# Queries of an attention kernel produced directly in the transposed layout, with the loop over heads written out

### What is the reference?

```python
c_q = hidden_states @ w_q_down                                  # 192 wide
q_nope = (c_q @ w_q_up_nope).reshape(b, s, H, DN)               # H = 32, DN = 128
q_rope = (c_q @ w_q_up_rope).reshape(b, s, H, DR)               # DR = 64
c_kv = hidden_states @ w_kv_down                                # 64 wide
q_rope, k_rope = _apply_rope(q_rope), _apply_rope(k_rope)
q_lat = jnp.einsum('bhsd,hdr->bhsr', q_nope, wuk)               # 64 wide
scores = q_lat . c_kv + q_rope . k_rope, scaled, causal mask
probs = jax.nn.softmax(scores, axis=-1)
out_lat = jnp.einsum('bhst,btr->bhsr', probs, c_kv)
out = (out_lat . wuv, heads side by side) @ w_out
```

### What does the change do?

Each query is made already transposed: the weights of one head are the stationary side, and all 512 tokens move. There is one bank for each head of the pair. VectorE multiplies the whole bank by a table whose first 64 rows are one and the others the cosine, and then multiplies the two rotary halves, 32 partitions each, by the sine, written with the halves swapped. GpSimd adds, ScalarE makes the high part, and GpSimd now makes the low part. TensorE's query transposes and ScalarE's latent copies are gone. The first pair of a sequence is made in four parts. The hardware loop inside attention is replaced by Python's, so all 16 pairs are written out; the loop over sequences stays.

```diff
-        def attention(b, slot_work, tail):
-            for u in range(BODY):
-                slot_work(0, u)
-            with loop(b[1], 1, BODIES - 1) as g:
-                for u in range(BODY):
+        def attention(slot_work, tail):
+            for g in range(BODIES):
+                for u in range(BODY + (tail if g == BODIES - 1 else 0)):
                     slot_work(g, u)
-            for u in range(BODY + tail):
-                slot_work(BODIES - 1, u)
+        EARLY, LATE = slice(0, 3 * P), slice(3 * P, S)
+        FIRST_PARTS = ((0, EARLY), (1, EARLY), (0, LATE), (1, LATE))
+        def q_index(b, n, head):
+            return 34 * b + 2 + 2 * n + head
...
-                def halves(b, n, half):
-                    m = 32 * b + 2 * n + half
-                    pool.wait_ge(q_rot_set, m + 1)
-                    rot = q_tok[:, :, :, KVL:HD].rearrange("p t h (k f) -> p (t h) k f", k=2)
-                    nc.gpsimd.tensor_tensor(rot, rot, q_sin[:, :, ::-1, :], ALU.add).then_inc(q_tok_set, 1)
+                def q_sum(m, head, par, cols=slice(0, S)):
+                    pool.wait_ge(q_rot_set, m + 1)
+                    q, turned = q_sums[par][64:P, head, cols], q_turned[par][64:P, head, cols]
+                    nc.gpsimd.tensor_tensor(q, q, turned, ALU.add).then_inc(q_sum_set, 1)
+                    pool.wait_ge(q_sum_set, m + 1)
+                def qT_low(m, head, par, cols=slice(0, S)):
+                    pool.wait_ge(qT_hi_set, m + 1)
+                    nc.gpsimd.tensor_tensor(qT_lo[par][:, head, cols], q_sums[par][:, head, cols],
+                                            f32(qT_hi[par][:, head, cols]), ALU.subtract).then_inc(qT_lo_set, 1)
...
                 def attend(b):
                     def work(g, u):
-                        if u % UNITS in (0, 2) and within(g, u, UNITS * LAST_PAIR - 1):
-                            halves(b, BODY_PAIRS * g + u // UNITS + 1, (u % UNITS) // 2)
+                        k, p = u % UNITS, u // UNITS
+                        if k < 4 and within(g, u, UNITS * LAST_PAIR - 1):
+                            m = q_index(b, BODY_PAIRS * g + p + 1, k // 2)
+                            if k % 2:
+                                qT_low(m, k // 2, (p + 1) % 2)
+                            else:
+                                if known(g, u, 1):
+                                    pool.wait_ge(prob_scaled, 80 * b + BODY * g + u)
+                                else:
+                                    pool.wait_ge(qT_lo_set, m)
+                                q_sum(m, k // 2, (p + 1) % 2)
                         if within(g, u, SLOTS - 1):
...
-                def q_products(b, n, half, opening):
...
-                    cols = [w[:, bass.ds(2 * n, 2), :].rearrange("p h r -> p (h r)") for w in (wq1_hi, wq1_lo, wq2)]
-                    for tt in range(2):
-                        rows = slice((2 * half + tt) * P, (2 * half + tt + 1) * P)
-                        parts = ((cq_hi[:, 0, rows], cols[0]), (cq_hi[:, 0, rows], cols[1]), (cq_lo[:, 0, rows], cols[0]),
-                                 (cq_hi[:, 1, rows], cols[2]), (cq_lo[:, 1, rows], cols[2]))
-                        for j, (c, w) in enumerate(parts):
-                            last = nc.tensor.matmul(q_ps[:, tt * 256:(tt + 1) * 256], c, w, start=(j == 0), stop=(j == 4))
+                def q_products(m, n, head, cols=slice(0, S), bank_free=True):
+                    if bank_free:
+                        pe.wait_ge(q_rot_set, m - 1)
+                    hi, lo, rest = (w[:, 2 * n + head, :]
+                                    for w in (wq1_hi, wq1_lo, wq2))
+                    parts = ((hi, cq_hi[:, 0, cols]), (lo, cq_hi[:, 0, cols]), (hi, cq_lo[:, 0, cols]),
+                             (rest, cq_hi[:, 1, cols]), (rest, cq_lo[:, 1, cols]))
+                    for j, (w, c) in enumerate(parts):
+                        last = nc.tensor.matmul(qT_ps[head][:, cols], w, c, start=(j == 0), stop=(j == 4))
                     last.then_inc(q_done, 1)
-                def q_transposes(b, n, half, opening):
...
-                    for h in range(2):
-                        for tt in range(2):
-                            last = nc.tensor.transpose(qT_ps[:, (2 * h + tt) * P:(2 * h + tt + 1) * P],
-                                                       q_tok[:, tt, h, :], ident[:])
-                    last.then_inc(qT_done, 1)
                 def scores(b, g, u):
-                    if u % UNITS == 0:
-                        pe.wait_ge(qT_hi_set, 2 * pair + 2)
-                        pe.wait_ge(qT_lo_set, 2 * pair + 2)
+                    if u % UNITS < 2:
+                        pe.wait_ge(qT_lo_set, q_index(b, BODY_PAIRS * g + u // UNITS, u % UNITS) + 1)
...
-                def q_latent(b, n, half):
...
-                    nc.scalar.activation(q_tok[:, :, :, 0:KVL].rearrange("p t h r -> p (t h) r"),
-                                         q_ps.rearrange("p (a r) -> p a r", r=HD)[:, :, 0:KVL],
-                                         ACT.Copy).then_inc(q_lat_set, 1)
...
+                def qT_high(m, head, par, cols=slice(0, S)):
+                    act.wait_ge(q_sum_set, m + 1)
+                    nc.scalar.activation(qT_hi[par][:, head, cols], q_sums[par][:, head, cols],
+                                         ACT.Copy).then_inc(qT_hi_set, 1)
...
-                def q_rotary(b, n, half):
...
-                    for tt in range(2):
...
-                        nc.vector.tensor_tensor(q_tok[:, tt, :, KVL:HD].rearrange("p h (k f) -> p h k f", k=2), q,
-                                                cos_sb[:, t, :].unsqueeze(1).unsqueeze(1).broadcast_to([P, 2, 2, HALF]),
-                                                ALU.mult)
-                        last = nc.vector.tensor_tensor(q_sin[:, 2 * tt:2 * tt + 2, :, :], q,
-                                                       sin_sb[:, t, :, :].unsqueeze(1).broadcast_to([P, 2, 2, HALF]),
-                                                       ALU.mult)
...
-                def qT_low(b, n, half, par):
...
-                    nc.vector.tensor_tensor(qT_lo[par][:, :, at], qT_ps.rearrange("p (h q) -> p h q", h=2),
-                                            f32(qT_hi[par][:, :, at]), ALU.subtract).then_inc(qT_lo_set, 1)
+                def q_rotary(m, head, par, cols=slice(0, S)):
+                    dve.wait_ge(q_done, m + 1)
+                    bank = qT_ps[head]
+                    q, turned = q_sums[par][:, head, cols], q_turned[par][:, head, cols]
+                    nc.vector.tensor_tensor(q, bank[:, cols], cosT[:, cols], ALU.mult)
+                    nc.vector.tensor_tensor(turned[64:96, :], bank[96:P, cols], sinT[96:P, cols], ALU.mult)
+                    nc.vector.tensor_tensor(turned[96:P, :], bank[64:96, cols], sinT[64:96, cols],
+                                            ALU.mult).then_inc(q_rot_set, 1)
```

More of the change, by code:

```diff
@@ L101, in rope_tables @@
     sin = np.sin(angle).astype(f).reshape(ST, P, HALF).transpose(1, 0, 2)
-    return np.ascontiguousarray(cos), np.ascontiguousarray(np.stack([sin, -sin], axis=2))
+    cosT = np.cos(angle).astype(f).T
+    sinT = np.sin(angle).astype(f).T
+    return (np.ascontiguousarray(cos), np.ascontiguousarray(np.stack([sin, -sin], axis=2)),
+            np.ascontiguousarray(cosT), np.ascontiguousarray(np.concatenate([sinT, -sinT], axis=0)))
 def build(nc, hidden, w_q_down, w_q_up_nope, w_q_up_rope, w_kv_down, w_k_rope, w_uk, w_uv, w_out,
           W_base, b_base, lora_A, lora_B, router_W, router_b, domain_prior, active,
-          rope_cos, rope_sin, out):
+          rope_cos, rope_sin, rope_cosT, rope_sinT, out):
     with ExitStack() as ctx:
@@ L200, in build @@
         assert after_staging <= after_outputs[0]
[L201 to L205, removed]
         stats = place("stats", [P, ST, 6], F32, after_outputs)
@@ L212, in build @@
         uv_nat = [place(f"uv_nat{i}", [P, 2, KVL], F32, after_outputs) for i in range(SLOTS_OUT)]
-        assert after_outputs[0] <= after_scores[0]
+        cosT = place("cosT", [P, S], F32, after_outputs)
+        sinT = place("sinT", [P, S], F32, after_outputs)
+        after_scores, turned_home = [after_outputs[0]], [after_outputs[0]]
+        qT_hi = [place(f"qT_hi{i}", [P, 2, S], F32R, after_outputs) for i in range(2)]
+        qT_lo = [place(f"qT_lo{i}", [P, 2, S], F32R, after_outputs) for i in range(2)]
+        q_turned = [place(f"q_turned{i}", [P, 2, S], F32, turned_home) for i in range(2)]
+        q_sums = [place(f"q_sums{i}", [P, 2, S], F32, turned_home) for i in range(2)]
         fold_staging = [after_scores[0]]
@@ L222, in build @@
         score_ps, probT_ps = X, Z
-        o_ps, out_ps, q_ps, qT_ps = Y[0][:, 0, :], Y[0][:, 1, :], Y[1][:, 0, :], Y[1][:, 1, :]
+        o_ps, out_ps, qT_ps = Y[0][:, 0, :], Y[0][:, 1, :], (Y[1][:, 0, :], Y[1][:, 1, :])
         weights_ps = (Z[0], Y[1][:, 1, :])
@@ L295, in build @@
```

(122 more changed lines are left out.)

4 lines of the change are left out of this document (removed).

### What does the profiler show before the change?

The page is one execution under the profiler, slowest core; times in us unless marked ns, Lnnn a source line. Parts: engine busy times, 40 slices in busy tenths (PEclk is TensorE's granted clock), DMA queues, the critical chain, the costliest instruction groups (busy, mean ns, idle before and its releaser), DMA issues.

```text
span 1306.3 us, 27806 instructions
## 1 busy us (share of the span) xinstructions
PE 1196.5 (92%) x8424; PEld 1007.7 (77%) x8424; DVE 849.7 (65%) x3281; ACT 639.9 (49%) x1818; POOL 510.1 (39%) x798
## 2 busy tenths in 40 slices
PE   5988999999896999999988799999979789999996
PEld 4657788887695788888777688888869678888876
DVE  4756666665774666666666566666667566666755
ACT  3645555555133555555413455555522465555541
POOL 1405444444212544454312354544521254444531
PEclk9999999999898999999989899999999999999998
DMA  8630000000100000000100000000010000000000
GB/s 260 203 117 2 1 1 0 0 2 2 33 33 3 2 1 1 0 1 2 34 31 3 3 2 1 1 0 2 2 33 33 1 1 2 1 0 0 3 1 33
DMA packets 21487, 27.64 MB, mean 21 GB/s; under 512 B 10198, under 2 KB 11990, under 8 KB 20730
## 3 DMA queue, kind: packets, MB, share of 16 engines
q1 hardware_dynamic: 19002, 21.45, 5.3%
q10 hardware_dynamic: 2368, 4.72, 1.1%
HBM read 21.97 MB, written 4.19 MB: 20 GB/s over the span
## 4 chain that ended last, share of the span: by engine, by line
PE 72%; issue 13%; DVE 9%; ACT 2%; POOL 2%; SPq 1%; DMA 1%; POOLq 0%; DVEq 0%; ACTq 0%
PE Y L893 13%; PE Y L867 10%; PE XZ L852 9%; PE Y L801 9%; PE XZ L831 5%; PE XZ L833 5%; PE XZ L832 5%; PE Y L581 4%; PE XZ L581 3%; PE Y L813 3%; PE XZ L560 1%; DVE qT_lo L1444 1%; DVE stats L1144 1%; DVE small L1496 1%; DVE XZ L1496 1%
## 5 line engine op out<-in xcount | busy, mean ns | idle before, releaser
L541 POOL TENSOR_TENSOR prob<-prob,small 128x512 f32<-128x512 f32 (+3 forms) x512 | 360.6, 720 | 440.1 <-DVE small L1451 439.4
L1496 DVE CUSTOM_DVE_ANT_0 XZ<-XZ,mask 128x512 f32<-128x512 f32 (+3 forms) x512 | 244.3, 508 | 289.1 <-issue 285.6
L1116 ACT ACTIVATE prob<-XZ,small 128x512 f32<-128x512 f32 (+3 forms) x512 | 266.6, 525 | 290.9 <-DVE small L1496 290.9
L831 PE MATMUL XZ<-kT_hi,qT_hi 128*128 128x512 f32 (+3 forms) x512 | 186.2, 364 | 25.0 <-DVE qT_lo L1444 14.9
L852 PE MATMUL XZ<-ident,prob 128*128 128x128 f32 x1280 | 195.5, 275 | 0.2
L833 PE MATMUL XZ<-kT_hi,qT_lo 128*128 128x512 f32 (+3 forms) x512 | 166.9, 326 | 0.0
L832 PE MATMUL XZ<-kT_lo,qT_hi 128*128 128x512 f32 (+3 forms) x512 | 166.1, 324 | 0.0
L852 PEld LDWEIGHTS XZ<-ident,prob 128*128 128x128 f32 x1280 | 147.6, 140 | 21.1 <-POOL prob L541 7.4
L867 PE MATMUL Y<-probT,ckv 128*64 128x384 f32 (+2 forms) x1280 | 152.3, 384 | 8.6 <-ACT probT L366 8.0
L366 ACT ACTIVATE probT<-XZ 128x512 f32<-128x512 f32 x192 | 114.6, 597 | 86.1 <-PE XZ L852 83.8
L485 POOL TENSOR_TENSOR q_tok<-q_tok,q_sin 128x256 f32<-128x256 f32 x128 | 93.4, 730 | 131.3 <-DVE q_sin L1436 130.8
(11 more groups left out here) (200 smaller groups left out, 2500.9 us busy)
## 6 DMA issues: line engine op xcount, KB each, us to landing
wout_nat<-in_L_attn_w_out_dram SPq DMA_DIRECT2D x16, 512.0 KB, 4.3
out_dram<-x_sb SPq DMA_DIRECT2D x16, 256.0 KB, 2.0
x_next<-_attn_hidden_states_dram SPq DMA_DIRECT2D x12, 256.0 KB, 3.1
wbase_nat<-in_L_ffn_W_base_dram ACTq DMA_DIRECT2D x1, 1024.0 KB, 5.5
x_sb<-_attn_hidden_states_dram ACTq DMA_DIRECT2D x4, 256.0 KB, 7.1
nope_a<-_L_attn_w_q_up_nope_dram ACTq DMA_DIRECT2D x1, 1024.0 KB, 6.2
rope_a<-_L_attn_w_q_up_rope_dram SPq DMA_DIRECT2D x1, 1024.0 KB, 10.2
rope_bb<-_L_attn_w_q_up_rope_dram SPq DMA_DIRECT2D x2, 512.0 KB, 12.9
```

The lines of the kernel that those rows point to most:

```text
L541: last = nc.gpsimd.tensor_tensor(prob[u % RING][:, c:c + w], prob[u % RING][:, c:c + w], inv_sum[:, u % RING, m:m + 1].broadcast_to([P, w] ...
L831: nc.tensor.matmul(bank[:, c:c + w], high, kT_hi[:, 0:w], start=True, stop=False)
L1116: last = nc.scalar.activation(prob[u % RING][:, c:c + w], score_ps[u % 2][:, c:c + w], ACT.Exp, bias=neg_max[:, u % RING, m:m + 1], scale= ...
L1496: last = nc.vector.tensor_tensor_reduce(bank, bank, mask[:, S - w:S], -1.0, HIGHEST, ALU.add, ALU.min, neg_max[:, u % RING, m:m + 1])
```

### How long did it take before?

| | |
|---|---|
| time, median of 3 | 1309.1 us |
| the profiled execution | 1308.28 us, span 1306.3 us, granted clock 0.978 |
| TensorE busy | 1196.5 us, 92% |
| VectorE busy | 849.7 us, 65% |
| ScalarE busy | 639.9 us, 49% |
| GpSimd busy | 510.1 us, 39% |
| chain that ended last | PE 72%, issue 13%, DVE 9%, ACT 2%, POOL 2% |

### What happened to the run time?

New time over old: 0.9729, so faster.

The changed kernel takes 1273.9 us (1273.2 to 1274.9), the kernel before, run beside it, 1309.1 us: a ratio of 0.9729, interval 0.9714 to 0.9744. That is 35 us less, where 69 were forecast, and outside the range.

A forecast was written before the change was run, and what follows sets the result against it. TensorE was taken to set the pace inside attention. Transposes 53, waits 12 and loop 8 sum to 73 us less, which makes 1236 us; 4 us added for new waits gives 1240 us, range 1222 to 1264.

The forecast's parts named there:

- the others fit into what is left: Steady pair of heads: GpSimd at about 10.9 us and VectorE at 10.4 to 11 us fit into 13.9 us.
- The term of the transposes: TensorE inside attention: query transposes go, two groups of 0.44 us in a pair, over 60 pairs 53 us.
- The loop's term: Attention loop: writing it out removes twelve edges, where scores wait on issue (9.9 us); 8 us taken as gain.
- The term of 12 us: TensorE's waits: transposes for GpSimd, 18.8 us, and scores for the low part, 14.9 us, go in part; 12 us gained.
- some new waits are likely; I add 4 us: Longer chain from rotary over GpSimd and ScalarE, ahead of the scaling of probabilities: new waits, 4 us added.
- the chain over GpSimd and ScalarE to the scaling of probabilities: From rotary over GpSimd, ScalarE and GpSimd again: gets longer, stands ahead of the scaling; 4 us for new waits.
- VectorE's load over the pair: VectorE in a steady pair: about 10.1 us becomes some 10.4 to 11 us, which fits.
- The size of the rotary operations: VectorE's rotary of queries: six operations on 512 elements in a pair, estimated at 0.6 us.
- worst case: GpSimd's low part waits for ScalarE, delays scaling over 1 us in 60 pairs: 1320 us; chance of slower 0.05.

### Why was the prediction half right?

**What bounds.** The forecast was that TensorE sets the pace of a pair of heads and that time taken from it is time gained. TensorE did set it before, 14.78 us busy of 14.80. After the change it is busy 13.55 of 14.25 us. The first part was right, "the others fit into what is left" was not.

**The term of the transposes, 53 us, was right in kind and too small.** TensorE's transposes of queries are gone, and 0.88 us were to leave each of 60 pairs. With ScalarE's copy moved ahead of the exponential, so that nothing holds TensorE, a pair takes 13.63 us against 14.75 in the kernel before: 1.12 us, or 67 us in 60 pairs. The transposes are 0.88 of it; the products with 512 columns moving take 1.16 and 1.19 us where two groups of ten matmuls took 1.19 and 1.25, another 0.09. The rest is not told apart.

**The loop's term, 8 us, was right in size and read from the wrong rows.** The kernel before with the loop alone written out measured 9 us less (ratio 0.9916, 0.9894 to 0.9938). But the 9.9 us in which scores waited on "issue" do not lie at the twelve edges: 3.22 and 3.16 us of them stand ahead of the first scores of the second and third sequence, and the other 3.6 us, in the last sequence, stayed with the loop written out. That the number came is in part luck.

**The term of 12 us, from waits of 34 us for GpSimd and for the low part of the queries, did not come.** The query transposes' wait for GpSimd, 18.8 us, is gone; 7.4 us of it lay inside attention. There the scores waited 11.9 us for the low part (nine times 1.32 us) and now wait 1.7. In the openings the first scores now wait 9.5 us for it, and the first products of queries have a new wait of 15.1 us, by the profile for the low part of the keys; the low part of the compressed queries, which they read, is signalled together with it. With 10.8 us of new waits for scaled probabilities and for the exponential, 34 us of waits became 37. The three stretches between attention stages went from 224.2 to 226.0 us; a part of this can be the lower clock there (0.91 to 0.93 instead of 0.93 to 0.95), which no run told apart. In the openings the chain now runs through GpSimd six times ahead of the first scores, sum and low part of the first two parts at 1.00 us each and of the third at 0.46 us each, with ScalarE between them.

**The step that failed is "some new waits are likely; I add 4 us".** This term was mis-sized: the wait of the product with the values for ScalarE's copy of the transposed probabilities grew from 8.0 to 48.0 us, by 40 us instead of 4. This is the main cause of the missing half, and it is shown: with that copy ahead of the exponential in ScalarE's order, and all work left in, the kernel took 1225.1 us instead of 1273.9, and the wait is gone from the trace. The terms as the runs show them, 67 us from the steady pair and 9 from the loop less 40 from this wait, make 36 us, where 35 were measured; the other waits, 34 us before and 37 after, nearly cancel.

**The mechanism behind it was looked for in the wrong place.** The prediction named the chain over GpSimd and ScalarE to the scaling of probabilities. TensorE's transposes wait 4.8 us in all for the scaling, and with 2.1 us of GpSimd's work taken out of each pair the kernel took 1271.7 us, hardly less. The chain that binds is VectorE in slots 0 to 2: output addition, maximum, low part of the attention output, three rotary operations, maximum, copy, addition, maximum, with no pause, then ScalarE's exponential, and only then the copy. The prediction summed VectorE's load over the pair (10.4 to 11 us) and found that it fits into 13.9 us. Measured are 11.25 us; it fits, and VectorE is idle 3 us of the pair, nearly all of it in slots 3 and 4. But where the load lies decides: with one of the two sine multiplications taken out of slot 0 the kernel took 1244.0 us, and with the like one of the other head taken out of slot 2 it took 1275.9 us.

**Why the gain was lost just there.** From the end of an output to the product with the values the kernel before took 8.80 us (479.51 to 488.31), with a copy that ended about as TensorE got there. VectorE had 1.2 us of pauses in that stretch. The change takes one group of transposes (0.44 us) out of it for TensorE and makes the rotary in it 1.3 us longer for VectorE (0.88 to 2.2 us), which uses the pauses up, while the low part of the queries, which VectorE lost, lay behind the maximum of slot 2, not ahead of it. So the stretch still takes 8.74 us (465.24 to 473.98), 0.06 less, and most of what the pair gained, 14.75 to 14.27, came from slots 3 and 4.

**The size of the rotary operations.** They were estimated at 0.6 us for 512 elements. They last 0.68 to 0.70 us, and start 0.69, 0.71 and 0.82 us apart, while the operation ahead of them, of 0.67 us, is followed after 0.59 us. Each sine multiplication starts only when the operation ahead of it has ended; it reads another group of 32 partitions than that one did. The Trainium skill, in "VectorE: DVE Perf Modes", section "Two Vector instructions with no wait between them", says that an instruction with an operand that starts in another such group than the operand of the one ahead is held until every earlier one has finished. The trace agrees, with starts 0.69 and 0.71 us apart.

**Two sums of the prediction do not come out.** With its own terms, 10.07 us less two of 0.67 and eight of 0.28, plus six of 0.6, VectorE's load is 10.1 us, below the 10.4 to 11 us that it gave. The eight old operations started 0.20 us apart and so freed less than eight times 0.28 us. And its worst case, 1 us lost against 0.88 gained in each of 60 pairs, makes 1316 us, or 1308 with the loop's 8 us; for 1320 the loss has to be 1.06 or 1.20 us.

### What carries over to other kernels?

When work leaves the bounding engine, a chain that was just as long as its work can become the bound. Before the change, look for those places where the engine arrives at about the same time as its operand, and ask what stands ahead of that operand's producer in its own program. A helper engine's busy share of a pair says nothing of it: the same 0.69 us cost 30 us in one slot and nothing in another, and an exchange of two instructions on ScalarE brought 49 us. Where a forecast says "the others still fit", check it slot by slot, at the hand-over that has the least slack.

### What did the runs show of the hardware?

An operation of VectorE on 32 partitions and 512 elements took as long (0.70 us) as one on 128 partitions (0.68), and one on 64 partitions 0.69. In the layout with tokens on the partitions, the rotary of a half pair was four operations on 128 elements in 0.88 us; in the turned one that of one head is three on 512 in 2.2 us, though two of them use a quarter of the partitions. On GpSimd too the sum on 64 partitions took 1.28 us and the low part on 128 partitions 1.29 us. The Trainium skill, in "Perfetto Trace Analysis", section "Optimizing GPSIMD Operations", calls GpSimd generally slower than other engines. The runs agree: the low part takes 1.29 us there and took 0.67 us on VectorE. Still, GpSimd's load did not bind a steady pair here; what the low part would have cost on VectorE in the new layout was not run.

A hardware loop's edges are not alike: three edges in one attention stage cost 0.36, 0.31 and 0.96 us over a pair without an edge. With the loop inside attention written out, the first scores of the second sequence also stood 0.14 us behind the low part that they wait for, instead of 1.85 us.
